# A DLRM tower: eight tables looked up instead of seven, eighteen gathered, and a new order of steps

### What is the reference?

```python
e = jnp.stack([tbl_0[ids[:, 0]], ..., tbl_25[ids[:, 25]]], axis=1)      # (2048, 26, 128)
combined = jnp.concatenate([dense[:, None, :], e], axis=1)               # 27 vectors
interactions = jnp.einsum('bnd,bmd->bnm', combined, combined)
z = jnp.concatenate([dense, interactions[:, _TRIU_I, _TRIU_J]], axis=1)  # 128 + 351
h = jnp.concatenate([z, dense], axis=1)                                  # 607
h = jnp.maximum(h @ W_top1 + b_top1, 0.0)                                # 607 x 512
h = jnp.maximum(h @ W_top2 + b_top2, 0.0)                                # 512 x 256
y = h @ W_top3                                                           # 256 x 1
```

### Which lines change?

Table 2 (1250 rows) joins the one-hot lookups, which makes 68 chunks in a unit, and the gathers of a unit fall to 36. The order of steps is written in one generator for all engines. The ring of one-hots has 20 places instead of 12. The lookups of a unit are all made while the unit before is worked on, one of them between the two halves of a tile's dots. E has slots of 27 columns, so the weights of a dot have 27 columns instead of 32. The indices are read straight from `ids_all`. The products of a unit are stored in one transfer instead of four, in the layout that they have in SBUF, and loaded back in 13 transfers instead of four; for the last tile six of the 13 are issued by ScalarE. Three tables may be in flight at the start instead of two. Both tiles of unit 0 are turned in the prologue. Before the scores of the last unit's first tile, TensorE does 20 transposes whose results are not used.

```diff
-ONE_HOT = [1, 10, 13, 14, 15, 22, 0]
+ONE_HOT = [1, 10, 13, 14, 15, 22, 0, 2]
-ONE_HOT_RING = 12
+ONE_HOT_RING = 20
+TABLES_IN_FLIGHT = 3
+WARMING = 20
...
+def prologue_steps():
+
+    turns = [(j, g) for j in range(TILES_PER_UNIT) for g in range(BANKFULS)]
+    for k in range(ONE_HOT_TABLES):
+        yield "look up", 0, k
+        for j, g in turns[k : k + 1] if k < ONE_HOT_TABLES - 1 else turns[k:]:
+            yield "turn", 0, j, g
...
+    elif j == 0:
+        yield "look up", u + 1, 0
+        yield "turn", u, j, 0
+        yield "look up", u + 1, 1
+        yield "turn", u, j, 1
+        yield "turn", u, j, 2
+        yield "look up", u + 1, 2
+        for g in range(3, BANKFULS):
+            yield "turn", u, j, g
+        yield "dots", u, j, 0
+        yield "look up", u + 1, BETWEEN[j]
+        yield "dots", u, j, 1
+        for i in range(H1_CHUNKS):
+            yield "hidden", u - 1, i
+    else:
+        yield "look up", u + 1, 4
+        yield "turn", u, j, 0
+        for i in range(H1_CHUNKS, HIDDEN):
+            yield "hidden", u - 1, i
+        yield "look up", u + 1, 5
+        yield "turn", u, j, 1
+        yield "look up", u + 1, 6
+        yield "scores", u - 1
+        yield "turn", u, j, 2
+        for k in range(7, ONE_HOT_TABLES - 1):
+            yield "look up", u + 1, k
+        for g in range(3, BANKFULS):
+            yield "turn", u, j, g
+        yield "dots", u, j, 0
+        yield "look up", u + 1, BETWEEN[j]
+        yield "dots", u, j, 1
...
-        E = sb("E", [P, 2, TILES_PER_UNIT, P * SLOT])
+        E = sb("E", [P, 2, TILES_PER_UNIT, P * VECTORS])
...
+            for u in range(UNITS):
                 for j in range(TILES_PER_UNIT):
...
+                    for g in range(BANKFULS):
+                        if u == 0:
                             pool.wait_ge(ids0_landed, 16)
-                            if n == 1 and j == 0 and not is_unit(u, 0):
-
-                                pool.wait_ge(idx_ready, unit_count)
...
+                        else:
+                            pool.wait_ge(ids_landed, 16)
+
+                            pool.wait_ge(turned_done[j][g], u)
+                        for n in gathers(g):
+                            f = GATHERED[n - 1]
+                            col = (u * TILES_PER_UNIT + j) * FEATURES + f
+                            pool.indirect_dma_start(
+                                out=rows[:, j, n, :], out_offset=None, in_=tables[f],
+                                in_offset=bass.IndirectOffsetOnAxis(ap=ids_all[:, col : col + 1], axis=0),
+                            ).then_inc(rows_landed[j][g], 16)
...
+            def move_unit(u):
+
+                for b in range(HALVES):
+                    sp.wait_ge(dots_read[b], (u + 1) * TILES_PER_UNIT)
+                if u >= 1:
+                    sp.wait_ge(pairs_landed, u * LOADS)
+                sp.dma_start(products, prods[:].rearrange("p m g -> p (m g)")).then_inc(prods_stored, 16)
+                if u + 2 < UNITS:
+                    load_ids((u + 2) * ID_GROUPS + 1)
+                sp.wait_ge(prods_stored, (u + 1) * 16)
...
+                for part in range(PAIR_PARTS):
+                    load_pairs(sp, part, products, UNIT_GROUPS, 0, pairs_landed)
...
+            def dot_products(u, j, half):
...
+                for x in range(HALF_GROUPS):
+                    for s in range(SAMPLES_PER_GROUP):
+                        at = ((half * HALF_GROUPS + x) * SAMPLES_PER_GROUP + s) * VECTORS
+                        vectors = E[:, q, j, at : at + VECTORS]
+                        last = nc.tensor.matmul(
+                            dots[half][s * QUADRANT : s * QUADRANT + VECTORS, x, :VECTORS], vectors, vectors,
+                            start=True, stop=True,
+                        )
+                last.then_inc(dots_done[half], 1)
```

More of the change, by code:

```diff
@@ L120, in top1_row_order, with first_unit_steps @@
     return list(range(DIM)) + list(range(DIM + PAIRS, 2 * DIM + PAIRS)) + pairs
+BETWEEN = {0: 3, 1: ONE_HOT_TABLES - 1}
+def prologue_steps():
[4 more added lines that the diff above has]
+            yield "turn", 0, j, g
+def first_unit_steps(j):
+    lookups = range(0, 4) if j == 0 else range(4, ONE_HOT_TABLES)
+    yield "dots", 0, j, 0
+    yield "look up", 1, lookups[0]
+    yield "dots", 0, j, 1
+    for k in lookups[1:]:
+        yield "look up", 1, k
@@ new lines, in tile_steps @@
+def tile_steps(u, j):
+    if u == 0:
+        yield from first_unit_steps(j)
+    elif u == LAST:
+        yield from last_unit_steps(j)
+    elif j == 0:
[29 more added lines that the diff above has]
+        yield "dots", u, j, 1
@@ new lines, in last_unit_steps @@
+def last_unit_steps(j):
+    u = LAST
+    if j == 0:
+        for g in range(BANKFULS):
+            yield "turn", u, j, g
+        yield "dots", u, j, 0
+        yield "hidden", u - 1, 0
+        yield "dots", u, j, 1
+        for i in range(1, H1_CHUNKS):
+            yield "hidden", u - 1, i
+    else:
+        for g in range(BANKFULS - 1):
+            yield "turn", u, j, g
+        yield "hidden", u - 1, H1_CHUNKS
+        yield "turn", u, j, BANKFULS - 1
+        yield "dots", u, j, 0
+        yield "hidden", u - 1, H1_CHUNKS + 1
+        yield "dots", u, j, 1
+        yield "scores", u - 1
@@ new lines, in last_mlp_steps, with all_steps, numbered, first_lookups_after_dots @@
+def last_mlp_steps():
+    for j in range(TILES_PER_UNIT):
+        for i in range(HIDDEN):
+            yield "last hidden", j, i
+        yield "last scores", j
+def all_steps():
+    yield from prologue_steps()
+    for u in range(UNITS):
+        for j in range(TILES_PER_UNIT):
+            yield from tile_steps(u, j)
+    yield from last_mlp_steps()
+def numbered(kinds):
+    return {step: i for i, step in enumerate(s for s in all_steps() if s[0] in kinds)}
+def first_lookups_after_dots():
+    found, tile = {}, None
+    for kind, *x in all_steps():
+        if kind == "dots" and x[2] == 1:
+            tile = (x[0], x[1])
+        elif kind == "look up" and tile is not None:
+            found[tile], tile = tuple(x), None
+    return found
@@ L123, in dlrm_tower @@
+ACC_USE = numbered({"look up", "hidden", "scores", "last hidden", "last scores"})
+MLP_USE = numbered({"hidden", "scores", "last hidden", "last scores"})
+AFTER_DOTS = first_lookups_after_dots()
+LOOKUPS = [s[1:] for s in all_steps() if s[0] == "look up"]
 def dlrm_tower(nc, dense, ids, one_hot_ids, tables, w1, w2, mlp_columns, out):
-    early = range(ONE_HOT_TABLES // 2 + 1)
-    late = range(len(early), ONE_HOT_TABLES)
     chunks_of, rows_of = zip(*(chunking(tables[f].shape[0]) for f in ONE_HOT))
@@ L130, in dlrm_tower @@
     first_chunk = [sum(chunks_of[:k]) for k in range(ONE_HOT_TABLES)]
-    early_chunks = first_chunk[late.start]
     max_chunks = max(chunks_of)
     chunk_kinds = sorted(set(chunks_of))
+    first_hot = {}
+    made = 0
+    for u, k in LOOKUPS:
+        first_hot[u, k] = made
+        made += chunks_of[k]
+    made_for = [
+        first_hot[u, k] + chunks_of[k]
+        for u in range(UNITS)
+        for k in [min((i + 1) * PER_ID_GROUP, ONE_HOT_TABLES) - 1 for i in range(ID_GROUPS)]
+    ]
+    read_for = {
+        u: max(ACC_USE["look up", u, k] for k in range(ONE_HOT_TABLES)) + 1 for u in range(UNITS)
+    }
     dense_v = dense.rearrange("(p t) d -> p t d", t=TILES)
@@ L221, in dlrm_tower @@
         row_number_done = sem("row_number_done")
-        spread_landed = [sem(f"spread_landed_{x}") for x in ("early", "late")]
+        spread_landed = [sem(f"spread_landed{q}") for q in range(2)]
         one_hot_ready = sem("one_hot_ready")
@@ L240, in dlrm_tower @@
         out_stored = sem("out_stored")
[L241 to L301, removed]
@@ L321, in ahead @@
[L321 to L335, removed]
-        block = ctx.enter_context(nc.Block())
-        def load_pairs(engine, part, cols, landed):
-            if part < PAIR_CHUNKS:
-                j0 = part * J_PER_CHUNK
+        W1_READY = PAIR_CHUNKS + 1
@@ new lines, in dlrm_tower, with bankful, gathers, turn_index @@
+        LOADS = 16 * PAIR_PARTS
+        def bankful(g):
+            return range(g * PER_BANK, min((g + 1) * PER_BANK, TRANSPOSED))
+        def gathers(g):
+            return [n for n in bankful(g) if n > 0]
+        def turn_index(u, j, g):
+            return (u * TILES_PER_UNIT + j) * BANKFULS + g
+        def e_slots(q, j):
+            return E[:, q, j, :].rearrange("p (g s n) -> p n s g", n=VECTORS, s=SAMPLES_PER_GROUP)
+        def acc_bank(step):
+            return acc[ACC_USE[step] % ACC_BANKS]
@@ L359, in move_last_tile @@
[L359 to L373, removed]
@@ L515, in _ @@
-            all_units(sp, unit)
-            sp.wait_ge(acc_read, last_scores_use(TILES_PER_UNIT) + 1)
+            load_ids(4)
+            for u in range(LAST):
+                load_ids((u + 1) * ID_GROUPS + 2)
+                load_dense(u + 1)
+                if u + 2 < UNITS:
```

(187 more changed lines are left out.)

681 lines of the change are left out of this document (229 added, 452 removed).

### What did one profiled run look like?

How to read it: one execution, slowest core, us unless ns; L and a number is a source line. 1 busy time by engine, 2 the same in 40 slices (tenths; PEclk the granted TensorE clock), 3 DMA queues, 4 the chain that set the end, 5 groups by cost and what they waited for, 6 DMA issues and landing times.

```text
span 428.9 us, 13458 instructions
## 1 busy us (share of the span) xinstructions
PE 330.9 (77%) x5924; PEld 303.8 (71%) x5924; DVE 172.6 (40%) x507; ACT 166.5 (39%) x303; POOL 297.2 (69%) x314
## 2 busy tenths in 40 slices
PE   0478459778988798767989698868979698738696
PEld 0477459667978697666978598767969696738685
DVE  1667466724327331814228312914336532601000
ACT  1244235441534244522455135531626263423422
POOL 6778717777777777777777777777777777777110
PEclk9998869896988999986999799988999999866989
DMA  7444923442246223541235324542236223644130
GB/s 170 157 159 156 251 71 104 117 131 52 62 112 166 77 69 101 128 124 52 63 108 138 111 57 112 126 122 55 67 119 163 74 61 112 152 120 87 37 45 11
DMA packets 46834, 45.02 MB, mean 105 GB/s; under 512 B 32029, under 2 KB 37876, under 8 KB 46776
## 3 DMA queue, kind: packets, MB, share of 16 engines
q1 hardware_dynamic: 36952, 24.12, 19.7%
q0 software_dynamic: 9824, 20.04, 18.2%
HBM read 38.15 MB, written 5.98 MB: 103 GB/s over the span
## 4 chain that ended last, share of the span: by engine, by line
POOL 45%; issue 21%; DMA 16%; PE 15%; SPq 1%; DVE 0%; POOLq 0%; ACT 0%; DVEq 0%
POOL rows L402 45%; DMA E<-table_in 9%; PE dots L856 6%; DMA rows<-table_in,idx 6%; PE turned L828 2%; PE acc L812 2%; PE acc L813 2%; PE acc L888 1%; DMA products_scratch<-prods 1%; PE acc L925 1%; PE acc L906 1%; DMA pairs_t<-products_scratch 1%; PE acc L875 1%; SPq L354 0%; SPq L350 0%
## 5 line engine op out<-in xcount | busy, mean ns | idle before, releaser
L402 POOL DMA_INDIRECT rows<-table_in,idx x304 | 294.8, 970 | 102.3 <-issue 101.0
L812 PE MATMUL acc<-one_hot,table_hi 125*128 125x256 f32 x464 | 131.0, 316 | 26.9 <-DVE one_hot L707 26.9
L813 PE MATMUL acc<-one_hot,table_lo 125*128 125x256 f32 x464 | 124.7, 301 | 0.0
L812 PEld LDWEIGHTS acc<-one_hot,table_hi 125*128 125x128 f32 x464 | 98.1, 211 | 31.7 <-issue 18.5
L707 DVE TENSOR_SCALAR one_hot<-ids_spread_early,row_number 125x256 fp32r<-125x256 int32 x256 | 79.8, 383 | 58.9 <-PE acc L813 58.9
L813 PEld LDWEIGHTS acc<-one_hot,table_lo 125*128 125x128 f32 x464 | 98.4, 212 | 0.0
L579 ACT COPY E<-turned 128x512 f32<-128x512 f32 x80 | 84.7, 1112 | 24.9 <-PE turned L828 24.7
L856 PE MATMUL dots<-E 128*32 128x27 f32 x4096 | 57.9, 201 | 37.4 <-issue 28.0
L856 PEld LDWEIGHTS dots<-E 128*32 128x32 f32 x4096 | 48.8, 115 | 47.3 <-issue 38.0
L775 DVE COPY prods<-dots 128x432 f32<-128x432 f32 x16 | 9.7, 608 | 147.3 <-PE dots L856 147.3
L828 PE MATMUL turned<-identity,rows 128*128 128x128 f32 x320 | 51.8, 299 | 21.0 <-DMA rows<-table_in,idx 21.0
(11 more groups left out here) (31 smaller groups left out, 145.2 us busy)
## 6 DMA issues: line engine op xcount, KB each, us to landing
products_scratch<-prods SPq DMA_DIRECT2D x28, 182.2 KB
rows<-table_in,idx POOLq DMA_INDIRECT x304, 2.5
ids_spread_early<-one_hot_ids_in SPq DMA_DIRECT2D x9, 512.0 KB
ids_spread_late<-one_hot_ids_in SPq DMA_DIRECT2D x8, 384.0 KB
E<-table_in SPq DMA_DIRECT2D x6, 500.0 KB
pairs_t<-products_scratch SPq DMA_DIRECT2D x14, 117.0 KB
rows<-dense_in SPq DMA_DIRECT2D x8, 128.0 KB
pairs_t<-products_scratch SPq DMA_DIRECT2D x7, 104.0 KB
```

Source lines behind the costliest of these rows:

```text
L402: pool.indirect_dma_start(out=rows[:, j, n, :], out_offset=None, in_=tables[f], in_offset=bass.IndirectOffsetOnAxis(ap=idx[:, q, col : col ...
L812: nc.tensor.matmul(bank[:, :UNIT], table_hi[:r, i, :], hot, start=(i == c0), stop=False)
L813: nc.tensor.matmul(bank[:, :UNIT], table_lo[:r, i, :], hot, start=False, stop=(i == c0 + chunks_of[k] - 1)).then_inc(one_hot_used, 1)
```

### How fast was the old version?

| what | value |
|---|---|
| time, median of 3 runs | 433.22 us (428.89 to 433.23) |
| time of the profiled execution | 430.68 us |
| span of the profiled execution | 428.9 us |
| TensorE matmul busy | 330.9 us (77%) |
| VectorE busy | 172.6 us (40%) |
| ScalarE busy | 166.5 us (39%) |
| GpSimd busy | 297.2 us (69%) |
| granted TensorE clock, mean | 0.904 |
| gathers: count, busy, mean of one | 304, 294.8 us, 970 ns |
| lookup matmuls with the high part: count, busy, mean | 464, 131.0 us, 316 ns |
| lookup matmuls with the low part: count, busy, mean | 464, 124.7 us, 301 ns |
| matmul busy in 200 to 250 us and in 300 to 350 us | 44.06 and 43.64 of 50 us |
| chain that ended last: GpSimd, issue, DMA, TensorE | 45%, 21%, 16%, 15% |

### What did the forecast say?

GpSimd's gathers were taken to set the pace before and after. From a span of 428.9 us, 20 and 9 came off and 2 were added: about 402 us of span, 404 us as time, range 396 to 418.

### Faster or slower?

The kernel now needs 8.1% more time.

The changed kernel takes 467.78 us (465.05 to 469.05 in 4 runs) against 433.23 us: 1.0811 times the time before, with a 95% interval of 1.0721 to 1.0901. It is 8% slower, where I had forecast 404 us.

The account below looks back on a forecast made before the run.

Parts of the forecast that it names:

- 16 gathers fewer: On GpSimd, 288 gathers in place of 304 as table 2 moves to the lookups; at 1.25 us each, worth 20 us.
- Gathers as the pace: Mid-run, GpSimd's gathers set the pace, 47 to 48 us a unit before, and still would at 45 us.
- the rival: TensorE, not GpSimd's gathers, becomes the bound, at about 52 us a unit; slower overall was given 0.03.
- TensorE's idle time: TensorE's 6 us idle in a unit just hold 20 more matmuls, 2.4 us, up to twice that at half clock.
- The early 9 us: GpSimd's idle 8.95 us before unit 1's first gather, waiting for VectorE's copied indices, goes away: 9 us less.
- The transfers: At the end, one store replaces the tile's four but thirteen loads replace four, on two queues: plus 1 to 3 us.
- The way to slower that I named: A lookup pair costs 0.62 us, TensorE needs 6 us more a unit and becomes the bound: 455 us; slower 0.03.

### Why was the prediction wrong?

I had forecast 404 us, from 16 gathers fewer (20 us), 9 us of early waiting gone and 2 us more at the end. It took 467.78 us. The kernel became slower because ScalarE's split of the pairs was put ahead of the copy of the first tile's last bankful into E. ScalarE works in order, so this copy, and with it the dots, now waits until the products of the unit before have been stored, loaded back and split. (The split is the cast of the products of pairs, reloaded from DRAM, to their high part; E holds the vectors that the dots multiply.) With the split alone moved to just ahead of the results of the first hidden layer, the changed kernel takes 430.0 us in place of 467.8, and TensorE's waits for copies into E fall from 62.5 to 16.9 us between 100 and 380 us.

**What turned a wait into 54 us a unit is that it closes a loop.** The first tile's dots, the rest of the unit on TensorE, store, loads, split, copy and the next unit's dots now stand one behind the other, and whatever any of them costs is paid in each unit. The loop can be measured, between the first and the seventh store, in two kernels. With the early split alone, put into the kernel before, a unit takes 49.3 us where it took 47.4 (in the longest of its four executions); in the changed kernel it takes 53.6. Of the 4.3 us between these two loops, the transfers are 1.9 (with the old ones put back, 53.6 becomes 51.7) and the eighth table 1.7 (with seven looked up, 53.6 becomes 51.8). The 0.7 us left, and whether the two parts add up exactly, was not tested. In the kernel before, the loop was only a little longer than the gathers, so the early split cost little there (1.0164 of the time, 1.0071 to 1.0257). In the changed kernel it costs 5.3 us a unit, since 48.3 us are left with the split moved.

**Gathers as the pace: this step failed.** I had argued that GpSimd's gathers set the pace before and would go on to do so at 45 us a unit. The unit took 53.6 us, and GpSimd itself waited 36.3 us for TensorE's transposes between 100 and 380 us; its last gather started at 408.56 us, 11 us later than before. Half of the step is right. Each gather kept its 1.25 us, and with the split moved and the old transfers put back the last gather starts 28.7 us earlier than before, near the 20 us of the 16 gathers and the 9 us of early waiting that I had counted. But the span there is only 3.8 us shorter (425.1 against 428.9 us). An end that hangs on the last gather is moved by fewer gathers only as long as nothing else takes its place, and I checked the rival by engine totals and not by following the order of the instructions on ScalarE, where the full diff shows the split in its new place.

**TensorE's idle time: not enough.** I had put the added table at 2.4 us a unit at full clock and up to twice that at half clock, and held that 6 us of idle time would take it in. The price of a pair, 0.24 us, was right, and 0.43 us at half clock. The room was not there. With the split moved, eight tables take 430.0 us and seven 422.25, 0.9914 and 0.975 of the kernel before. With the split left early the eighth table costs more, 18.5 us (467.78 against 449.29). With the split moved and eight tables, the span goes on for 55 us after the last gather (377.9 of 432.8 us), and GpSimd waits for TensorE; with seven, it goes on for 34 us (385.95 of 419.5 us), and TensorE waits for gathered rows. The execution that was profiled with eight took 434.83 us, so these rows overstate the distance. TensorE also starts later with eight: the first store of products starts at 83.2 to 84.2 us with eight tables and at 77.9 with seven, as one more table of 1250 rows has to come in first. It never makes that up. What beyond the start and the 20 matmuls keeps TensorE back, half clock or the copies between its steps, no run separates.

**The early 9 us: right.** I had read GpSimd's idle 8.95 us as the wait for copied indices and counted it as gain. Seven tables with the split moved have the same 38 gathers a unit as before, and there the last gather starts at 385.95 us, not 397.59. That is 11.6 us earlier, 2.7 more than the wait that I had read.

**The transfers: seen in the wrong place.** I had counted thirteen loads for four, and one store for four, only at the end of the run, as plus 1 to 3 us. In the kernel with seven tables and the split moved, the time from the last gather to the end is 33.6 us against 31.3, so plus 2.3 is about right there, though that difference includes whatever else changed at the end. But the same transfers are in each unit. The 13 loads take 10.0 us to issue, against 2.8 for four. The single store wins part of it back: the loads begin 4.5 us after the store began, against 7.9 to 8.4 with four stores. With the early split in place the transfers cost 11.9 us in all (467.78 against 455.85), with the split moved 7.3 us (430.0 against 422.72).

**The way to slower that I named was not the one that came.** It was that a lookup pair would cost what its rows count as busy, 0.62 us. A pair stayed at 0.24 us at full clock and 0.43 at half; the busy time counts overlapping matmuls twice. Its 455 us lies nearer to the result than my forecast, but by another mechanism, and TensorE was idle 11.53 us in one piece where it should have been full.

**The clock followed.** The granted clock was 0.84 to 0.87 between 140 and 302 us against 0.88 to 0.94 before. Behind a hole of 11.5 us in TensorE's work, sixteen lookup matmuls took 3.5 us (212.7 to 216.2) where sixteen at full clock took 1.9 (229.75 to 231.6): 1.6 us that the wait cost there on top of itself. It was that much in three of six units and less in the others, and the kernel before has such slow lookups too (187.6 to 190.1 us, behind a wait of 3.2 us), so what the clock cost in all is not known. It goes with the wait: with the split moved and the old transfers the mean over 140 to 302 us is 0.92, the same as before. With the split alone moved it is 0.89.

### What carries over to other kernels?

When a change reorders steps, follow each in-order engine and ask of every wait what stands behind it that doesn't need it: here one cast, moved from ahead of a copy to behind the dots, gave 37.8 us of 467.8, though no engine was busy for more than 73% of the span. Ask also whether a new wait closes a loop from one stage to the next; in a loop the cost of a transfer or of a matmul is paid in each round. When an engine sets the pace, moving work from it helps only down to the second one, and the distance from its last instruction to the end tells whether it still decides: 31 us before, 56 us once the gathers were fewer.

### What did the runs show of the hardware?

- Issuing is a cost of its own, and here it did not go by bytes: on SyncE 13 loads of 13 to 29 KB take 10.01 us, 0.77 us each, four loads of 13 to 117 KB 2.81 us, 0.70 us each, and one store of 864 KB takes 0.33 us. The Trainium skill, DMA: Bandwidth & Descriptors, section "Issuing engines are not separate DMA queues", says that the time to initiate a DMA is usually small relative to the DMA itself. For one load that is still so, 0.77 us against the 2.66 us from the end of the last issue to its landing. For thirteen in a row on one queue it isn't: 10.0 us of issues.
- Fewer packets did not help by themselves. With the split moved, the new transfers have 33063 packets and 430.0 us, the old ones 44802 packets and 422.72 us.
- Slots of 27 columns in place of 32 moved little: a dot's matmul has a mean of 204 ns against 201 and its weight load 115 ns in both, and ScalarE's copy of a lookup into E takes 431 ns against 410.
